# Reordering the edge MLP of a four-layer graph network, and its front's feature loads

### What is the reference?

```python
gathered = feat[src]                                             # layer 0
per_node_rel = segment_sum(gathered, dst * R + etypes, N * R)
out = einsum('nri,rio->no', per_node_rel, weight)
...
m = concatenate([x[src], x[dst], edge_attr], -1)                 # layer 2
m = relu(m @ W1.T + b1) @ W2.T + b2                              # hidden width 128
aggr = zeros_like(x).at[dst].add(m)
gi, gh = aggr @ W_ih.T + b_ih, x @ W_hh.T + b_hh                 # then GRU gates
```

### What was edited?

In the edge MLP TensorE issues the total of a tile before the turn of the tile three ahead and the hide of the tile two ahead. Biases are made four tiles ahead, in four buffers; since 33 is no multiple of four, a phase of 0 to 3 is carried through the iterations. ScalarE makes the first staging copies before it copies the gate weights. In the front the features by rows are no longer loaded; the sum of squares is taken from the transposed features, in four pieces with a semaphore each, and the sizes of the layer weights are taken at a later unit.

```diff
             for rows in (slice(0, D), slice(D, P)):
                 sp.dma_start(wf[rows, :], a["w0"]).then_inc(w_landed, 16)
-            sp.dma_start(x_rows.rearrange("p (b d) -> p b d", d=D), a["x"].rearrange("(b p) d -> p b d", p=P)).then_inc(x_landed, 16)
-            for rows in (slice(0, D), slice(D, P)):
-                sp.dma_start(xf[rows, :], a["xT"]).then_inc(xT_landed, 16)
+            for k, (lo, hi) in enumerate(pieces):
+                for rows in (slice(0, D), slice(D, P)):
+                    sp.dma_start(xf[rows, lo * P:hi * P], a["xT"][:, lo * P:hi * P]).then_inc(xT_landed[k], 16)
...
-            act.wait_ge(x_landed, 16)
-            act.activation(x_parts[:, 0:NB * D], x_rows, ACT.Square, accum_out=squares[:, 1:2]).then_inc(squared, 1)
-            act.wait_ge(rooted, 1)
-            act.activation(squares[:], scale[:], ACT.Sqrt).then_inc(rooted, 1)
+            for k, (lo, hi) in enumerate(pieces):
+                act.wait_ge(xT_landed[k], 32)
+                act.activation(x_parts[:, lo * P:hi * P], xf[:, lo * P:hi * P], ACT.Square,
+                               accum_out=squares[:, 1 + k:2 + k]).then_inc(squared, 1)
+            act.wait_ge(rooted, 2)
+            act.activation(roots[:], scale[:], ACT.Sqrt).then_inc(rooted, 1)
             act.wait_ge(scaled, 1)
             act.activation(w_parts[:, 0, :], wf, ACT.Copy, scale=scale[:, 0:1]).then_inc(w_high, 1)
-            act.wait_ge(xT_landed, 32)
             high(0)
-            act.wait_ge(loaded, total)
-            act.activation(size_w, m.w1[:], ACT.Abs).then_inc(sized, 1)
-            act.activation(size_b, m.b1[:], ACT.Abs).then_inc(sized, 1)
             for u in range(units):
+                if u == 21:
+                    act.wait_ge(loaded, total)
+                    act.activation(size_w, m.w1[:], ACT.Abs).then_inc(sized, 1)
+                    act.activation(size_b, m.b1[:], ACT.Abs).then_inc(sized, 1)
...
-    act_in = take(3 * HID).rearrange("p (k d) -> p k d", k=3)
+    act_in = take(4 * HID).rearrange("p (k d) -> p k d", k=4)
...
-            iteration(2 * k + 1, 1, k, buffer)
-            iteration(2 * k + 2, 0, k, buffer)
+            iteration(2 * k + 1, 1 + 2 * buffer, k, buffer)
+            iteration(2 * k + 2, (2 + 2 * buffer) % 4, k, buffer)
...
+            for h in range(3):
+                restage(0, h)
             act.wait_ge(t.weights_made, 3)
             act.copy(sum_gates, m.ps[:, 6, 0:4 * D]).then_inc(t.weights_made, 1)
             act.copy(degree_gates, m.ps[:, 7, 0:4 * D]).then_inc(t.weights_made, 1)
-            for h in range(3):
-                restage(0, h)
...
                 for u in range(n):
+                    total(i, phase, u)
                     if more or u + 3 < n:
-                        turn(i, odd, u + 3)
+                        turn(i, phase, u + 3)
                     if more or u + 2 < n:
-                        hide(i, odd, u + 2)
-                    total(i, odd, u)
+                        hide(i, phase, u + 2)
...
-                wait(dve, hidden, g - 2)
-                dve.scalar_tensor_tensor(act_in[:, u % 3, :], wc, m.attr[:, bass.ds(g, 1)],
+                wait(dve, hidden, g - 3)
+                dve.scalar_tensor_tensor(act_in[:, (phase + u) % 4, :], wc, m.attr[:, bass.ds(g, 1)],
                                          feat[:, u % RING0, :], op0=ALU.mult, op1=ALU.add).then_inc(biased, 1)
...
-                    if more or u + 3 < n:
-                        bias(i, odd, u + 3)
+                    if more or u + 4 < n:
+                        bias(i, phase, u + 4)
```

More of the change, by code:

```diff
@@ L245, in front @@
     x_parts = m.x_parts
-    x_rows = m.h.rearrange("p b d -> p (b d)")
     at = 2 * R * D
@@ L270, in sem @@
             return ctx.enter_context(nc.semaphore(name))
-        squares, scale, unscale = sb("squares", [P, 2]), sb("scale", [P, 2]), sb("unscale", [P, 1])
+        squares, roots = sb("squares", [P, 1 + len(pieces)]), sb("roots", [P, 2])
+        scale, unscale = sb("scale", [P, 2]), sb("unscale", [P, 1])
         supers_before, super_, super_i = sb("supers_before", [P, PG]), sb("super", [P, PG]), sb("super_i", [P, PG], I32)
@@ L275, in front @@
         wide, wide_late = sb("wide", [P, PG]), sb("wide_late", [P, NB - 1])
-        supers_landed, w_landed, x_landed, xT_landed = sem("supers_landed"), sem("w_landed"), sem("x_landed"), sem("xT_landed")
+        supers_landed, w_landed = sem("supers_landed"), sem("w_landed")
+        xT_landed = [sem(f"xT_landed{k}") for k in range(len(pieces))]
         edges_landed, loaded = sem("edges_landed"), m.loaded
@@ L353, in _ @@
         def _(pe):
-            pe.wait_ge(squared, 2)
+            pe.wait_ge(squared, 1 + len(pieces))
             pe.wait_ge(ones_made, 1)
-            nc.tensor.matmul(m.ps[:, 7, 0:2], ones_d[:], squares[:], start=True, stop=True).then_inc(spread, 1)
+            nc.tensor.matmul(m.ps[:, 7, 0:1 + len(pieces)], ones_d[:], squares[:], start=True, stop=True).then_inc(spread, 1)
             pe.wait_ge(w_low, 1)
@@ L362, in _ @@
                     pe.wait_ge(act_copied if by_act[u - 4] else dve_copied, copies_before(u - 4) + 1)
-                if u == 23:
+                if u == 35:
                     pe.wait_ge(sized, 2)
@@ L429, in find_scales @@
                 dve.wait_ge(spread, 1)
-                dve.tensor_scalar(scale[:], m.ps[:, 7, 0:2], 1e-30, None, ALU.max).then_inc(rooted, 1)
-                dve.wait_ge(rooted, 2)
-                then_next(dve.reciprocal(scale[:], squares[:]))
+                dve.tensor_scalar(scale[:, 0:1], m.ps[:, 7, 0:1], 1e-30, None, ALU.max).then_inc(rooted, 1)
+                then_next(dve.tensor_reduce(scale[:, 1:2], m.ps[:, 7, 1:1 + len(pieces)], axis=AX.X, op=ALU.add))
+                dve.wait_ge(step, at)
+                dve.tensor_scalar(scale[:, 1:2], scale[:, 1:2], 1e-30, None, ALU.max).then_inc(rooted, 1)
+                dve.wait_ge(rooted, 3)
+                then_next(dve.reciprocal(scale[:], roots[:]))
                 dve.wait_ge(step, at)
@@ L548, in _ @@
             low(0)
-            chores = {22: bound, 5: lambda: low(1), 11: lambda: low(2), 17: lambda: low(3), 20: localize, 23: relate, 26: gates,
+            chores = {34: bound, 5: lambda: low(1), 11: lambda: low(2), 17: lambda: low(3), 20: localize, 23: relate, 26: gates,
                       35: find_grains, 65: lambda: split_rows(0), 68: lambda: split_rows(1), 71: lambda: split_rows(2),
@@ L552, in _ @@
             for u in range(units):
-                if u in chores and u == 22:
+                if u in chores and u == 34:
                     chores[u]()
@@ L559, in _ @@
                     dve.tensor_scalar(y[:, u % ring, :], sums_of(u), unscale[:], None, ALU.mult).then_inc(dve_copied, 1)
-                if u in chores and u != 22:
+                if u in chores and u != 34:
                     chores[u]()
@@ L1368, in edge_mlp_and_tail @@
     few = THIRD
-    assert RING0 % few == 0
     words = PER * P // 4
@@ L1420, in restage, with turn @@
                 act.copy(stage[:, h * THIRD:h * THIRD + n], m.src[:, bass.ds(i * RING0 + h * THIRD, n)]).then_inc(staged, 1)
-            def turn(i, odd, u):
+            def turn(i, phase, u):
                 g = i * RING0 + u
@@ L1425, in turn, with relu @@
                 wait(act, hidden, g - 1)
-                act.copy(turned_hot[:, (odd + u) % 2, :], m.ps[:, 2, 0:P]).then_inc(turned, 1)
-            def relu(i, odd, u):
+                act.copy(turned_hot[:, (phase + u) % 2, :], m.ps[:, 2, 0:P]).then_inc(turned, 1)
+            def relu(i, phase, u):
                 g = i * RING0 + u
@@ L1431, in relu @@
                 wait(act, summed, g - 1, ET)
-                act.activation(act_out[:, (odd + u) % 2, :], m.ps[:, 4 + (odd + u) % 2, 0:HID], ACT.Relu).then_inc(activated, 1)
+                act.activation(act_out[:, (phase + u) % 2, :], m.ps[:, 4 + (phase + u) % 2, 0:HID], ACT.Relu).then_inc(activated, 1)
             def tail(k, u, buffer, n, all_added):
@@ L1460, in tail, with iteration @@
                     act.activation(parts[:, 2 * buffer:2 * buffer + n, D:2 * D], rest[:, 0:n, :], ACT.Copy, scale=LOW).then_inc(step, 1)
-            def iteration(i, odd, k, buffer):
+            def iteration(i, phase, k, buffer):
                 n, more = tiles_of(i), not (isinstance(i, int) and i == last)
@@ L1465, in iteration @@
                     if more or u + 3 < n:
-                        turn(i, odd, u + 3)
+                        turn(i, phase, u + 3)
                     if more or u + 2 < n:
-                        relu(i, odd, u + 2)
+                        relu(i, phase, u + 2)
                     if u == 1 and k is not None:
@@ L1472, in iteration @@
                         restage(i + 1, u // THIRD - 1)
-                    if k is not None and not odd:
+                    if k is not None and not phase % 2:
                         tail(k, u, buffer, 2, ET + RING0 * i + LATE)
```

(46 more changed lines are left out.)

### What did one profiled run look like?

One profiled execution on the slowest core, in us unless ns is written; L12 is line 12 of the kernel. 1 busy time (PEld: TensorE's weight loads), 2 busy tenths in 40 slices (PEclk: granted clock), 3 DMA queues, 4 the chain that ended last, 5 costly groups with the idle time before them and its releaser, 6 DMA issues. The chain is left out here.

```text
span 5035.0 us, 106073 instructions
## 1 busy us (share of the span) xinstructions
PE 3667.9 (73%) x21821; PEld 2571.8 (51%) x21821; DVE 3142.1 (62%) x7890; ACT 2316.4 (46%) x6368; POOL 3097.5 (62%) x3284
## 2 busy tenths in 40 slices
PE   4666666666666666659997577878878787887885
PEld 1333333333333333334555466666666666666664
DVE  4677777777777777752112566666666666666665
ACT  4566666666666666641100244443434344344442
POOL 3377777777777777730000377777777676777771
PEclk9755555555555555559998799999999999999997
DMA  9521222122212221127672344444444444444442
GB/s 322 214 52 26 52 52 52 27 52 52 52 27 52 52 52 48 30 66 303 269 283 86 111 131 117 130 115 126 115 121 120 111 128 111 125 113 114 127 117 62
DMA packets 420668, 543.09 MB, mean 108 GB/s; under 512 B 91660, under 2 KB 353548, under 8 KB 407484
## 3 DMA queue, kind: packets, MB, share of 16 engines
q1 hardware_dynamic: 314988, 374.70, 22.1%
q0 software_dynamic: 105168, 162.77, 14.4%
HBM read 438.34 MB, written 98.81 MB: 107 GB/s over the span
## 5 line engine op out<-in xcount | busy, mean ns | idle before, releaser
L1497 POOL DMA_INDIRECT store<-p_table,store x1612 | 1523.0, 945 | 1210.8 <-ACT store L1420 739.8
L677 POOL DMA_INDIRECT store<-rel_table,store x1612 | 1522.3, 944 | 553.3 <-issue 490.8
L701 PE MATMUL ps<-store 128*65 128x128 f32 x3224 | 1052.3, 437 | 491.9 <-DMA store<-rel_table,store 339.1
L1550 PE MATMUL ps<-arena,ident 128*128 128x128 f32 x3224 | 708.2, 303 | 341.0 <-DVE arena L1654 292.3
L1432 ACT ACTIVATE store<-ps 128x128 f32<-128x128 f32 x1612 | 448.9, 278 | 1071.3 <-PE ps L1560 1005.0
L701 PEld LDWEIGHTS ps<-store 128*65 128x65 f32 x3224 | 496.6, 212 | 863.5 <-DVE arena L751 608.4
L1662 DVE TENSOR_TENSOR arena<-arena,ps 128x128 f32 x1612 | 461.5, 286 | 685.5 <-PE ps L1560 570.7
L641 ACT CAST arena<-ps 128x392 fp8e4<-128x392 f32 x784 | 799.9, 1020 | 0.0
L751 DVE TENSOR_TENSOR arena<-arena,ps 65x128 f32 x1612 | 451.8, 280 | 540.3 <-PE ps L701 415.4
L1550 PEld LDWEIGHTS ps<-arena,ident 128*128 128x128 f32 x3224 | 508.0, 198 | 508.3 <-ACT store L1432 274.1
L639 ACT ACTIVATE arena<-ps,less 128x392 bf16<-128x392 f32 x784 | 460.2, 587 | 635.0 <-PE ps L692 600.4
(11 more groups left out here) (210 smaller groups left out, 3266.3 us busy)
## 6 DMA issues: line engine op xcount, KB each, us to landing
arena<-counts SPq DMA_DIRECT2D x36, 3136.0 KB, 10.3
arena<-q_table SPq DMA_DIRECT2D x1612, 64.0 KB
rel_table<-arena SPq DMA_DIRECT2D x49, 1024.0 KB, 5.9
counts<-arena SPq DMA_DIRECT2D x12, 3136.0 KB
arena<-counts SPq DMA_DIRECT2D x24, 1536.0 KB
store<-rel_table,store POOLq DMA_INDIRECT x1612
store<-p_table,store POOLq DMA_INDIRECT x1612
arena<-in_xT SPq DMA_DIRECT2D x2, 1568.0 KB, 20.5
```

Of the source, the lines that this page charges most:

```text
L677: pool.indirect_dma_start(feat[:, u, 0:D], None, table, bass.IndirectOffsetOnAxis(ap=stage[:, u:u + 1], axis=0)).then_inc(landed[u], 16)
L701: nc.tensor.matmul(m.ps[0:D + 1, u % 3, 0:P], feat[:, u, :], onehot[:, u, :], start=True, stop=True).then_inc(summed, 1)
L1497: pool.indirect_dma_start(feat[:, u, :], None, p_table, bass.IndirectOffsetOnAxis(ap=stage[:, u:u + 1], axis=0)).then_inc(landed[u], 16)
L1550: nc.tensor.matmul(m.ps[:, 4 + (odd + u) % 2, 0:HID], m.ident[:], act_in[:, u % 3, :], start=True, stop=False)
```

### How long did it take before?

| what | value |
|---|---|
| time, median of 3 | 5031.73 us |
| profiled execution | 5036.67 us, span 5035.0 us |
| granted TensorE clock, mean | 0.76 |
| PE busy | 3667.9 us (73%) |
| DVE busy | 3142.1 us (62%) |
| POOL busy | 3097.5 us (62%) |
| ACT busy | 2316.4 us (46%) |
| edge MLP | 1612 gathers of 945 ns, 1523.0 us |

### What happened to the run time?

The kernel now needs 2.7% less time.

The changed kernel takes 4894.17 us (median of four runs, 4892.59 to 4897.3), the kernel before 5029.92 us beside it. The ratio is 0.973, with a 95% interval of 0.9713 to 0.9747: 136 us less. The profiled execution has a span of 4893.1 us, 141.9 less than before; that is 6 us more than the times differ by, because the profiled execution of the kernel before (5036.67 us) lies 7 us above its median.

A forecast was written before the change was run, and what follows sets the result against it. The consuming side was taken to pace the edge MLP before, GpSimd's 41 us per 33 tiles after. Terms of 117, 15, 15 and 8 us made 155 together; with 10 kept back, 4885 us was predicted, range 4855 to 4955.

The forecast's parts named there:

- The limit: Edge MLP: the consuming side sets the pace before at 1.325 us a tile; after the change GpSimd binds.
- The waits on staging: Edge MLP: GpSimd's waits on staging copies go, 117 us over the stage.
- the rate of 1.24 us: Edge MLP: GpSimd gathers a tile in 1.24 us, 945 ns plus 0.29 us of issue.
- The front: Front: first eviction moves from 49.0 to near 41, so the table stores that bind there start 8 us sooner.
- The first staging copies: Edge MLP start: first gather moves from 2828.7 to about 2813, no longer behind the gate weights, 15 us.
- The backlog at the end: Edge MLP end: the 21 or so gathered tiles still unconsumed after the last gather shrink to a few, 15 us.
- The ten microseconds kept back for loop boundaries: Loop boundaries: 10 us held back from the gain, as VectorE stood still there for over 2 us twice.
- the account of the two halves: Edge MLP: earlier totals and a fourth bias buffer loosen the bias loop, about 6 us in 33 tiles of 43.7.
- the fourth buffer bridges VectorE's comparisons: Edge MLP: a fourth bias buffer carries TensorE over 1.6 us comparisons, three in 33 tiles, 0.9 us less at each.
- The way to a slower time: Edge MLP: TensorE waits for the relu before transposing, 0.05 us more per tile, giving 5090 us; slower 0.03.

### Why was the prediction right, and which of its terms were off?

**Main cause.** Before, the edge MLP was paced by the engines that consume gathered tiles, 1.325 us a tile, while GpSimd could gather one in 1.25 us and waited on staging copies (which hand it the indices of the next tiles, and are made only as tiles are consumed). With the new order of the totals and the deeper bias buffers together, consumption outruns the gathers and GpSimd sets the pace: from first to last gather 2012.8 us instead of 2110.0, staging waits inside the middle of the stage 0.9 us instead of 113.9, biases waiting 310.4 us for gathers over the stage instead of 17.6. With both of these put back, the order and the buffers, and all else changed, the kernel took 5008.3 us against 4894.17, so this part is worth 114 us of 136.

**The limit was read rightly, and some of the closeness was luck.** The prediction said that the consuming side sets the pace before and GpSimd after. So it took the gain from GpSimd's own waits on staging, 117 us, and not from the longer waits of TensorE (226.3 us on the biases) or ScalarE (842 us ahead of the relus). It forecast 4885 us, a gain of about 145 after a reserve of 10; 4894.17 was measured, a gain of 136. Its terms came to 155 us and the same parts of the traces to 142.6; the reserve, kept for something else that did not happen, covered most of the difference. The Trainium skill, DMA: Bandwidth & Descriptors, section SWDGE vs HWDGE vs iDMA, says that for DMAs issued from GpSimd a program on its own cores computes the descriptors. The trace agrees so far as it shows GpSimd busy for 945 ns with every gather while the DMA engines are busy for only 0.47 of the time inside the stage.

**The waits on staging: 117 us forecast, 97.2 measured.** This term was mis-sized, the largest error of the sum. The 117 us are what all the waits put down to staging add up to inside the stage. 82 of the 86 such waits ended up as ordinary gaps of about 0.30 us in the changed kernel: the time put down to issue rose from 470.9 to 490.2 us, 19.3 us. A wait stands where a gap would have stood anyway, so only its excess over that gap can be won. The same slip is in the rate of 1.24 us that the prediction gave GpSimd: it spread 373.7 us of issue gaps over all 1284 gathers, though only 1207 of them had such a gap, 0.31 us each. With 945 ns that makes 1.25 us, and 1612 gathers at 1.249 us are the 2012.8 us that were measured.

**The front: 8 us forecast, 11.6 measured.** The table stores, which follow the first evictions, were to start 8 us sooner once the first eviction of ScalarE no longer waits for the last parameter load; they start 11.6 us sooner. The direction and the place were right, the size was not. The forecast put the first eviction near 41 us; it came at 36.7, because the transposed features had all landed by 24.3 us, where one load of them and the load by rows had needed until 33.6. Whether the load left out or the four pieces did this, no run separates. With the front put back alone the kernel took 4904.45 us, 10.3 more.

**The first staging copies: 15 us forecast, 15.0 read from the trace.** Made ahead of the gate weights, they let the first gather of the stage start sooner. Putting them back behind the gate weights alone gave 4908.19 us, 14.0 more.

**The backlog at the end: 15 us forecast, 16.2 measured.** The last add came 26.0 us behind the last gather before and 9.8 after; 20 adds were still to be done then before, and 11 after. A side that waits for its supply has little left to do when the supply ends.

**The ten microseconds kept back for loop boundaries** did not show as a cost. VectorE's adds still stand still for up to 2.6 us at a time there, but GpSimd keeps gathering, waiting 0.9 us in 1700 on the staging copies.

**What was off is the account of the two halves.** The prediction said that the bias, queued behind an add that waits for a total, closes the loop, in these rows of the kernel before:

```profile
4000.89 0.29 DVE L1662 TENSOR_TENSOR arena<-arena,ps 128x128 f32 x1 [0.60 <-PE ps L1560]
4001.11 0.35 DVE L1654 SCALAR_TENSOR_TENSOR arena<-ps,attr,store 128x128 f32<-128x128 f32 x1
4001.60 0.46 PE L1550 MATMUL ps<-arena,ident 128*128 128x128 f32 x2
```

It expected about 6 us in 33 tiles from the new order and the fourth bias buffer together, where by its own figures 43.7 less 41 us were needed, and did not ask whether one of them would do. One does. With the order put back alone the kernel took 4892.36 us, with three bias buffers alone 4892.04 us, both no slower than the whole change, and what the second adds cannot be seen, since GpSimd hides it. Nor did the waits on the bias line have to go: with three buffers TensorE still waited 211.5 us on it in 1700, against 226.3 before, and lost no time by it.

What each gives to the consuming side can be read where GpSimd does not yet hide it. In these kernels the stage begins with 14 gathered tiles at hand, and the first 33 intervals between relus took 29.5 us in the changed kernel, 32.1 with the order put back, 31.0 with three bias buffers and 34.9 with both put back. So together they save 5.4 us there, near the 6 that were forecast; the new order alone saves 3.9 and the fourth buffer alone 2.8. TensorE's granted clock was 0.93 to 0.95 in these stretches. Even with both put back a tile took 1.06 us here, less than GpSimd's 1.25, while over the whole stage the gathers of that kernel stood 1.32 us apart. The dense work of layer 3 is not yet among the first tiles; that it makes the consuming side the slower one is the likely reading, but no run leaves it out, and what each half saves beside it was not measured. That the fourth buffer bridges VectorE's comparisons of 1.6 us, which make the one-hot tiles, was only argued.

**The way to a slower time did not come.** It was feared that TensorE, with totals first, would wait for the relu before it could turn the next tile. No wait of a total for a relu is put down in the 1700 us inside the stage; the totals wait 78.2 us there for adds. In the timeline of the changed kernel the relus of a short stretch start 0.78 us apart:

```profile
3999.59 0.28 ACT L1437 ACTIVATE store<-ps 128x128 f32<-128x128 f32 x1 [0.26 <-PE ps L1558]
4000.37 0.28 ACT L1437 ACTIVATE store<-ps 128x128 f32<-128x128 f32 x1 [0.26 <-PE ps L1558]
4001.15 0.28 ACT L1437 ACTIVATE store<-ps 128x128 f32<-128x128 f32 x1 [0.26 <-PE ps L1558]
4001.93 0.28 ACT L1437 ACTIVATE store<-ps 128x128 f32<-128x128 f32 x1 [0.18 <-PE ps L1558]
```

In the kernel before they were 0.78 to 1.03 us apart in a stretch as short:

```profile
4000.79 0.28 ACT L1432 ACTIVATE store<-ps 128x128 f32<-128x128 f32 x1 [0.53 <-PE ps L1560]
4001.57 0.28 ACT L1432 ACTIVATE store<-ps 128x128 f32<-128x128 f32 x1 [0.34 <-PE ps L1560]
4002.55 0.28 ACT L1432 ACTIVATE store<-ps 128x128 f32<-128x128 f32 x1 [0.54 <-PE ps L1560]
4003.58 0.28 ACT L1432 ACTIVATE store<-ps 128x128 f32<-128x128 f32 x1 [0.60 <-PE ps L1560]
```

The relu used to be released by a total (L1560), which freed its buffer; now it is released by its own hide (L1558), as the total is long done.

### What carries over to other kernels?

Where two sides of a ring run at nearly the same rate, find which of them waits, take the other's own rate as the floor, and forecast that floor; waits inside the faster loop are then worth nothing, however long their sum. When two remedies are put in at once against a gap of a few per cent, each may be enough alone, and only undoing each and then both tells. A producer that becomes the limit makes its first start count in full, and leaves less to be done behind its last item.

### What did the runs show that was not expected?

A memset of 0.12 us between two gathers on GpSimd did not change their usual spacing of 1.25 us: the 0.30 us between them shrank to 0.19 behind the memset. So work put into this gap need not lengthen the spacing of the gathers. With the memset came 19 longer gaps of 1.52 to 1.65 us, one every 81 gathers; in the changed kernel no gap between two gathers of this stage is over 0.4 us. The cause of these gaps no run here shows.

The kernel with the totals last and three bias buffers spread over 25 us (4994.1 to 5019.26), while every kernel in which GpSimd sets the pace stayed within 5 us. The kernel before, paced in the same way, spread over 5.7 us in the four runs beside the changed kernel, but over 17.3 us in nine others (5022.62 to 5039.96). So a stage paced by several engines that wait on each other varied more from run to run here than one paced by GpSimd; why was not looked into.
